# First attention: GpSimd adds the mask for 28 of 32 units in groups that make no mask tiles, for 24 in the others

## The edit

`by_pool` says which units have their mask added by GpSimd. It now depends on the group. In a group in which mask tiles are made it is as before: `j` > 0. In the other 12 groups the units with `j` = 0 and `half` = 1 go to GpSimd as well, so that TensorE keeps only those with `j` = 0 and `half` = 0. The running count of such adds, on which VectorE waits, follows.

```diff
-        SUMMED = HG - 1
...
-        by_pool = lambda u: place(u)[1] >= HG - SUMMED
-
-        sums_before = lambda it, u: it * 8 * SUMMED + sum(by_pool(x) for x in range(u))
+        def by_pool(it, u):
+
+            makes_masks = it == 0 or it % G == G - 1 and it < NBG - 1
+            _, j, half = place(u)
+            return j > 0 or half == 1 and not makes_masks
+
+        def sums_before(it, u):
+
+            return sum(by_pool(g, x) for g in range(it) for x in range(U)) + sum(by_pool(it, x) for x in range(u))
...
-                    if not by_pool(u):
+                    if not by_pool(it, u):
                         if g == 0 and j == 0:
                             pe.wait_ge(mask_made, r * KT + tile + 1)
                         for i in range(2):
...
-                                       k_stack[:, g % 2, j, 512 * i:512 * (i + 1)], start=by_pool(u), stop=True)
+                                       k_stack[:, g % 2, j, 512 * i:512 * (i + 1)], start=by_pool(it, u), stop=True)
...
-                    if by_pool(u):
+                    if by_pool(it, u):
                         dve.wait_ge(summed, sums_before(it, u) + 1)
...
                 def add_mask(r, g, it, u, number):
-                    if not by_pool(u):
+                    if not by_pool(it, u):
                         return
```

## The computation

```python
q = (x @ Wq + bq).reshape(B, S, N_HEAD, HEAD_DIM).transpose(0, 2, 1, 3)
k = (x @ Wk + bk).reshape(B, S, N_HEAD, HEAD_DIM).transpose(0, 2, 1, 3)
v = (x @ Wv + bv).reshape(B, S, N_HEAD, HEAD_DIM).transpose(0, 2, 1, 3)
scores = jnp.einsum('bhqd,bhkd->bhqk', q / math.sqrt(HEAD_DIM), k)
scores = scores + attention_bias
scores = jnp.where(src_mask, -jnp.inf, scores.astype(jnp.float32))
probs = jax.nn.softmax(scores, axis=-1).astype(v.dtype)
ctx = jnp.einsum('bhqk,bhkd->bhqd', probs, v)
```

## Baseline

| what | value |
|---|---|
| time, median of 3 | 4182.16 us (4180.64 to 4186.59) |
| the profiled execution: its time, its span | 4180.86 us, 4179.1 us |
| busy, whole span: TensorE, VectorE, ScalarE, GpSimd | 95%, 62%, 50%, 32% |
| first to last store of the first attention's results by GpSimd | 481.2 to 1513.4 us |
| GpSimd's add of a mask tile to a bias tile | 384 times, mean 2154 ns |
| GpSimd's making of a mask tile | 32 times, mean 1046 ns |
| VectorE's add of the bias, its copy of transposed weights | 512 times each, mean 1212 and 688 ns |
| a bias load of 512 KB | 512 times, median 5.8 us from issue to landing |

### Its profile

The page is one execution under the profiler, slowest core; times in us unless marked ns, Lnnn a source line. Parts: engine busy times, 40 slices in busy tenths (PEclk is TensorE's granted clock), DMA queues, the critical chain, the costliest instruction groups (busy, mean ns, idle before and its releaser), DMA issues. The chain is left out here.

```text
span 4179.1 us, 70280 instructions
## 1 busy us (share of the span) xinstructions
PE 3962.9 (95%) x25256; PEld 3031.6 (73%) x25320; DVE 2579.2 (62%) x4888; ACT 2074.8 (50%) x3792; POOL 1341.8 (32%) x1073
## 2 busy tenths in 40 slices
PE   5999899999999979999999999899999789999999
PEld 3777566666666658888888778666666568888887
DVE  8996788888888864333333434488888753333332
ACT  4342788888888852111111223588889721111211
POOL 2110788888798832222222100000000011111111
PEclk8999999999999989999999999999999989999999
DMA  6877999999999960101111288633343230000000
GB/s 219 300 280 286 354 335 331 339 331 333 342 328 338 317 206 26 35 31 31 31 33 44 95 303 296 221 140 133 122 148 111 92 106 31 31 31 31 31 31 21
DMA packets 388114, 714.66 MB, mean 171 GB/s; under 512 B 32164, under 2 KB 184740, under 8 KB 387768
## 3 DMA queue, kind: packets, MB, share of 16 engines
q1 hardware_dynamic: 385992, 708.32, 48.2%
q10 hardware_dynamic: 1776, 1.84, 0.1%
HBM read 517.07 MB, written 192.98 MB: 170 GB/s over the span
## 5 line engine op out<-in xcount | busy, mean ns | idle before, releaser
L2267 DVE TENSOR_TENSOR ff_act_l<-ff_act_full,ff_act_h 128x512 fp32r<-128x512 f32 x256 | 219.5, 857 | 992.9 <-POOL ff_act_h L2235 992.9
L561 POOL TENSOR_TENSOR bias<-bias,mask 128x1024 f32<-128x1024 f32 x384 | 813.1, 2154 | 12.2 <-DMA bias<-bias 10.0
L2201 ACT ACTIVATE ff_act_full<-psum,ff_b 128x512 f32<-128x512 f32 x256 | 176.6, 690 | 1249.6 <-PE psum L92 1249.6
L454 DVE CUSTOM_DVE_ANT_0 shifted<-psum,bias 128x1024 f32<-128x1024 f32 x512 | 620.6, 1212 | 51.4 <-PE psum L386 43.5
L508 ACT ACTIVATE weights<-shifted,least 128x1024 f32<-128x1024 f32 x512 | 590.0, 1152 | 70.4 <-DVE least L454 63.7
L2235 POOL TENSOR_SCALAR ff_act_h<-ff_act_full 128x512 fp32r<-128x512 f32 x256 | 163.8, 640 | 1249.9 <-ACT ff_act_full L2201 1249.9
L396 PE MATMUL psum<-ident,weights 128*128 128x128 f32 x4096 | 556.3, 279 | 2.9 <-ACT turned L516 1.5
L396 PEld LDWEIGHTS psum<-ident,weights 128*128 128x128 f32 x4096 | 445.2, 141 | 155.7 <-issue 132.8
L900 ACT ACTIVATE weights<-shifted,least 128x896 f32<-128x896 f32 (+7 forms) x512 | 395.4, 772 | 71.4 <-DVE least L842 64.5
L463 DVE COPY turned<-psum 128x512 f32<-128x512 f32 x512 | 352.5, 688 | 101.3 <-PE psum L396 101.3
L90 PE MATMUL psum<-ff_w_h,ff_act_h 128*128 128x512 f32 x1024 | 402.5, 393 | 1.5 <-DVE ff_act_l L2267 1.5
(11 more groups left out here) (297 smaller groups left out, 7325.2 us busy)
## 6 DMA issues: line engine op xcount, KB each, us to landing
bias<-bias SPq DMA_DIRECT2D x512, 512.0 KB, 5.8
k_stack<-k_stack_rows SPq DMA_DIRECT2D x128, 512.0 KB, 6.8
q_stack_rows<-out_h SPq DMA_DIRECT2D x128, 256.0 KB, 2.6
q_stack_rows<-out_l SPq DMA_DIRECT2D x128, 256.0 KB, 2.7
k_stack_rows<-out_h SPq DMA_DIRECT2D x128, 256.0 KB, 3.0
k_stack_rows<-out_l SPq DMA_DIRECT2D x128, 256.0 KB, 3.1
q_pair<-q_stack_rows SPq DMA_DIRECT2D x64, 512.0 KB, 6.6
q_stack<-q_stack_rows SPq DMA_DIRECT2D x64, 512.0 KB, 5.4
```

Of the source, the lines that this page charges most:

```text
L454: dve.tensor_tensor_reduce(out=shifted[:, u % 2, :], in0=psum[:, bank:bank + 2, :].rearrange("p b n -> p (b n)"), in1=bias[:, u % RING, :] ...
L561: pool.tensor_tensor(bias[:, u % RING, :], bias[:, u % RING, :], mask[:, tile, :], ALU.add).then_inc(summed, 1)
```

## Measured

Run time stayed within half a per cent, down by 0.35%.

The changed kernel took 4167.28 us (median of 6 runs, 4165.58 to 4169.34) against 4181.92 us before (6 runs): 14.6 us less, a ratio of 0.9965 with a 95% interval of 0.9953 to 0.9977. It is faster, and lies inside the forecast range.

A forecast was written before the change was run, and what follows sets the result against it. TensorE was taken to bound the first attention. Removing two mask matmuls from each of 48 units at 0.38 us saves 18 us, all on the path that sets the end, giving 4164 us, range 4158 to 4175.

The forecast's parts named there:

- TensorE as the bound: First attention: TensorE sets the pace, busy for 66.79 of 67 us at a granted clock of 1.00.
- 0.38 us per unit, 18 us in all: First attention, TensorE: two mask matmuls fewer save 0.38 us in each of 48 units, 18 us, all on the path.
- A nearly full GpSimd delays nobody: Changed groups: one more add of 2.15 us per eight units leaves GpSimd about 0.6 us idle, without slowing TensorE.
- Transfers with little room: First attention: DMA engines' share rises from 0.95 to 0.97; bias loads, asked for eight units ahead, cause little waiting.
- The feared stall from late loads: Late bias loads hold GpSimd, stalling VectorE 24 x 2.15 = 52 us, ending at 4216 us; chance of slower 0.03.

## Afterwards

### Why the prediction held, and where its sum was off

**The main cause.** The kernel became faster because 96 mask matmuls left TensorE, which bounds the first attention. Where only this was done (nobody added the mask for the 48 units), eight units took 16.37 us instead of 16.70, and the first attention, from GpSimd's first to its last store of results, 1016.6 us instead of 1032.2. Where TensorE kept its matmuls and GpSimd added as well, eight units took 16.69 us and that stage 1034.7 us. The changed kernel has both parts: 1020.4 us. On the whole kernel that is 4167.28 us against 4181.92, ratio 0.9965 (0.9953 to 0.9977); the forecast was 4164, range 4158 to 4175. Two misses, told below, took 2.9 and 3.8 us from the 18 us that were forecast for the stage; the width of the range covered them, not the sum.

**TensorE as the bound: right.** After the change TensorE was busy for 82.00 of 82 us in a stretch of changed groups (those that make no mask tiles), at a granted clock of 1.00.

**0.38 us per unit, 18 us in all: the term was mis-sized.** It was taken from the masked unit alone, 1.82 against 1.44 us. The unit behind it ran in 2.43 us then and takes 2.50 now. Over the whole period of eight units the saving is 0.32 us, 48 x 0.32 = 15.4 us. The weight loads bear on this: those for the transpositions behind a masked unit began 0.23 us ahead of their first matmul (1052.35 and 1052.58 us before the change), without the mask matmuls only 0.03 us ahead (1044.56 and 1044.59 us). No run isolates that part, so why the next unit grew stays open. The page "TensorE: Matmul & The Clock Gate" of the Trainium skill, section "Back-to-back issue gap", says that the spacing in a stream is set by matmul and weight load together, about 131 ns a matmul of 512 columns, and about 216 ns for an isolated one. By an estimate from these two figures, two matmuls would be worth 0.26 to 0.43 us; the measured 0.32 lies between.

**"A nearly full GpSimd delays nobody": right in the changed groups, wrong behind the mask-making ones.** In the changed groups 0.6 us of idle time of GpSimd per eight units was forecast, 0.67 to 0.69 were measured, and the pace was the same (16.37 us) where nobody added the mask and GpSimd idled for 2.77 us. VectorE's bias add kept its mean (1212 ns before, 1211 after) and so did its copy (688 ns). In the kernel before, the bias add took 1210 ns on average where GpSimd was busy all through it (355 of 512) and 1215 ns where GpSimd was idle (51), the copy 688 and 692 ns. By the page "SBUF — State Buffer" of the Trainium skill, section "Who interferes with whom", a VectorE instruction with at most one SBUF input, outside its two-port modes, does not contend with GpSimd; for these two, which take one input from PSUM, the trace agrees.

The step that failed was to count GpSimd's work by the group for which it is done. GpSimd adds six units ahead, so behind a mask-making group units 1 and 9 of the changed group are added in sets in which the mask tiles of the group before are still made, and the two sets of eight units in which GpSimd did so took 18.14 us each. VectorE waited 1.16 to 1.52 us, TensorE 1.10 to 1.11 behind it, and 1.28 us were lost at each of three places, 3.8 us in all. It is the add of unit 1 that does this: with unit 9 of those three groups put back on TensorE VectorE's wait stayed at 1.18 us and the stage at 1021.25 us; with unit 1 put back instead the wait vanished, and the stage fell to 1017.4 us. That add delays GpSimd's add of unit 6 in the next set, which stands behind two mask tiles in its order and before the change had 0.1 us to spare. A sum of lag over both sets was the first explanation of the loss, and putting unit 9 back refuted it.

**Transfers with little room: right that they wait little.** The busy share of the DMA engines was 0.96 in the changed groups (0.97 forecast, 0.94 in the same stretch before), a bias load took 5.9 us from issue to landing (5.8 before), and GpSimd waited 9.5 us in all for bias loads (10.0 before), all of it before 450 us, at the start of the stage. The feared stall from late loads did not come; the one that came was GpSimd's own order of work.

**How far GpSimd can be loaded.** With 28 of 32 units in the mask-making groups too (the very first excepted), four sets of eight units in a row took GpSimd 18.15 us each at each of the three places, and the kernel took 4177.73 us, only 0.1% less than before: 12 more units off TensorE gave 3.8 us, and the three places cost 15.1 us where they cost 3.8 in the changed kernel.

### What to carry to other kernels

Take the worth of removed work from a whole period of the engine that bounds, not from the one unit that holds it: the neighbour can give part of it back (0.38 us became 0.32). Where an engine runs ahead, book its new work at the time at which it does it, not in the group it belongs to, and look for the item in its queue with the least time to spare. A mean idle time of 0.6 us per period did not show that one add, behind the making of two mask tiles, had only 0.1 us to spare.

### What the runs showed of the hardware that was not expected

Two mask matmuls of 512 columns, at a granted clock of 1.00, were worth 0.32 us in the stream, though the masked unit itself was longer by 0.38 us. Apart from that VectorE kept its own durations: with GpSimd busy for 76.44 of 82 us, where it had been for 66.47, the means of VectorE's bias add and copy did not move by more than 1 ns.
